# LSTM inputs of later steps merged into one float32r-part product per gate and sequence

## What was changed

The inputs of all later steps of a length (p = 2 and 3) become one product per gate and sequence, 340 and 384 columns wide, into the bank behind the first step's columns, from float32r parts of weights and hidden values. `states` then adds each step's state product to its columns. ScalarE makes the high parts (`high`), VectorE the low ones (`low`), which replaces `spread`. The merged product of a sequence stands in TensorE's queue right ahead of that sequence's first state products. The class statistics on VectorE are cut into pieces and put at other places, and the transposes of the fourth length read the strided windows.

```diff
+        LWi = sb("LWi", [P, 2, 2, N], F32R, at_r1)
+        LWp = {2: LWi[:, 0], 3: LWi[:, 1]}
+        runh, runl = zh, zl
...
+        def gate(u, gt, p, st=0):
+            a = st * NW[p] if p > 1 else 0
+            return ps[:, GATES * u + gt, a:a + NW[p]]
...
+            for p in LWp:
+                copy(LWp[p][:, 0, :], LW[:, p, 0, :], "lw_hi")
...
+                    def high(u, p):
+                        act.wait_ge(lstm["h"][u], STEP0[p])
+                        act.activation(later_runs(runh, u, p), later_windows(u, p), ACT.Copy)\
+                           .then_inc(s["r_hi"], 1)
                     between = 2 if st else 1
-                    gates(0, 0, GATES)
+                    gates(0, 0, 2)
+                    if p > 1 and st == 0:
+                        high(1, p)
+                    gates(0, 2, GATES)
                     gates(1, 0, between)
                     cell_tanh(0)
                     gates(1, between, GATES)
+                    if st == p and p in (1, 2):
+                        high(0, p + 1)
                     cell_tanh(1)
...
-                    def spread(u):
-                        dve.tensor_copy(runs[:, u, a:q + 1, 0:NW[q]],
...
+                    def low(u, p):
+                        dve.wait_ge(s["r_hi"], 2 * (p - 2) + u + 1)
+                        dve.tensor_tensor(later_runs(runl, u, p), later_windows(u, p),
+                                          later_runs(runh, u, p).bitcast(F32), ALU.subtract)\
+                           .then_inc(s["r_lo"], 1)
...
-                    if spreads:
-                        spread(0)
+                    if p > 1 and st == 0:
+                        low(1, p)
+                    if final and st == 2:
+                        class_moments(1)
                     new_state(1)
-                    if spreads:
-                        spread(1)
-                    if final and st < OWN:
-                        class_stats(st)
-                    if final and 0 < st <= OWN:
-                        class_shift(st - 1)
+                    if final and st == 0:
+                        class_stats(0)
+                        class_moments(0)
+                        class_epsilon(0)
+                    if final and st == 1:
+                        class_stats(1)
+                        class_shift(0)
+                    if final and st == 2:
+                        class_epsilon(1)
+                    if final and st == 3:
+                        class_shift(1)
+                    if st == p and p in (1, 2):
+                        low(0, p + 1)
...
-                        mm = turn(ps[:, GATES * u + 1, c * P:(c + 1) * P], runs[:, u, c, 0:P])
+                        mm = turn(ps[:, GATES * u + 1, c * P:(c + 1) * P], window(u, p, c))
...
+            def later_inputs(u, p):
+                n = NW[p]
+                pe.wait_ge(s["lw_lo"], p)
+                pe.wait_ge(s["r_lo"], 2 * (p - 2) + u + 1)
+                wh, wl = LWp[p][:, 0, :], LWp[p][:, 1, :]
+                for k, gt in enumerate((*FIRST, 1)):
+                    if gt != 1:
+                        pe.wait_ge(lstm["act"][u], gates_before(p, 0) + k + 1)
+                    elif p == SKIPS - 1:
+                        pe.wait_ge(s["z_sum"], u + 1)
+                    dst = ps[:, GATES * u + gt, n:(p + 1) * n]
+                    w = slice(gt * P, (gt + 1) * P)
+                    hi, lo = (v[:, u, 0:p * n] for v in (runh, runl))
+                    pe.matmul(dst, wh[:, w], hi, start=True, stop=False)
+                    pe.matmul(dst, wl[:, w], hi, start=False, stop=False)
+                    pe.matmul(dst, wh[:, w], lo, start=False, stop=True)
...
-                for st in range(1, p + 1):
+                if p == 1:
                     for u in range(OWN):
-                        inputs(u, p, st)
+                        inputs(u, 1, 1)
                     for u in range(OWN):
-                        states(u, p, st)
+                        states(u, 1, 1)
+                if p > 1:
+                    for u in range(OWN):
+                        later_inputs(u, p)
+                        states(u, p, 1)
+                    for st in range(2, p + 1):
+                        for u in range(OWN):
+                            states(u, p, st)
```

More of the change, by code:

```diff
@@ L55 @@
 LAST = 13
-LW_SPLIT = 4
 ROWPACK = {3: (0, 0), 2: (1, 0), 0: (1, 384), 1: (2, 0)}
@@ L247, in build @@
         s1b = ExitStack()
+        at_r1 = ExitStack()
+        LWi = sb("LWi", [P, 2, 2, N], F32R, at_r1)
+        at_r1.close()
         r1 = sb("r1", [P, 2, HT, N], F32, s1b)
@@ L293, in build @@
             t_lo t_cp t_bm t_bmc k_hi k_lo k_agg k_cp k_w0 k_h1 k_z k_zh k_zl k_h2 k_h3 k_h3l lw_b
-            ld_x3c z_tc z_sum z_tr z_st z_ag z_ve z_rs z_nb z_ap y_ap st_out""".split()
+            lw_hi lw_lo r_hi r_lo ld_x3c z_tc z_sum z_tr z_st z_ag z_ve z_rs z_nb z_ap y_ap st_out""".split()
         s = {n: sem(n) for n in S_NAMES}
@@ L299, in build @@
         lstm = {n: [sem(f"lstm_{n}{u}") for u in range(2)]
-                for n in ("mm", "act", "ig", "fc", "c", "tc", "h", "runs")}
+                for n in ("mm", "act", "ig", "fc", "c", "tc", "h")}
         def rows4(v):
@@ L329, in gates_before, with merged, later_windows, later_runs @@
             return len(ORDER) * (STEP0[p] + st) - (p + (st > 0))
-        def gate(u, gt, p):
-            return ps[:, GATES * u + gt, 0:NW[p]]
+        def merged(p, st):
+            return p > 1 and st > 0
+        def gate(u, gt, p, st=0):
+            a = st * NW[p] if p > 1 else 0
+            return ps[:, GATES * u + gt, a:a + NW[p]]
         def window(u, p, st):
             return H3[:, u, st:st + (NW[p] - 1) * (p + 1) + 1:p + 1]
-        def in_runs(p, st):
-            return p >= 2 and st > 0
+        def later_windows(u, p):
+            return H3[:, u, 0:NW[p] * (p + 1)].rearrange("p (n s) -> p s n", s=p + 1)[:, 1:, :]
+        def later_runs(v, u, p):
+            return v[:, u, 0:p * NW[p]].rearrange("p (s n) -> p s n", s=p)
         POWERBANK, FCBANK, BIASBANK, TURNBANK = (6, 6, 6, 1), (3, 4), (1, 2), (2, 4, 7, 0)
@@ L751, in _ @@
             act.wait_ge(s["ld_lstm"], 16 * SKIPS)
-            copy(LWh, LW[:, 0, 0, :], "w_split")
+            copy(LWh, LW[:, 0, 0, :], "lw_hi")
             for b in range(OWN):
@@ L781, in gates @@
                             act.wait_ge(lstm["mm"][u], gates_before(p, st) + k + 1)
-                            act.activation(ga[:, u, gt, 0:n], gate(u, gt, p), ACT.Tanh if gt == 2 else ACT.Sigmoid,
+                            act.activation(ga[:, u, gt, 0:n], gate(u, gt, p, st), ACT.Tanh if gt == 2 else ACT.Sigmoid,
                                            bias=lbias[:, p, gt:gt + 1]).then_inc(lstm["act"][u], 1)
@@ L1342, in _ @@
             third_low(1)
-            dve.wait_ge(s["w_split"], LW_SPLIT - 1)
-            sub(LWh, LWl, LW[:, 0, 0, :], "w_split")
+            dve.wait_ge(s["lw_hi"], 1)
+            sub(LWh, LWl, LW[:, 0, 0, :], "lw_lo")
+            for k, p in enumerate(LWp):
+                dve.wait_ge(s["lw_hi"], k + 2)
+                sub(LWp[p][:, 0, :], LWp[p][:, 1, :], LW[:, p, 0, :], "lw_lo")
             for b in range(OWN):
@@ L1382, in new_state @@
                                           tc[:, u, 0:n], ALU.mult).then_inc(lstm["h"][u], 1)
-                    def spread(u):
-                        q = p + 1
-                        a = 0 if q == SKIPS - 1 else 1
-                        dve.wait_ge(lstm["h"][u], done + 1)
-                        dve.tensor_copy(runs[:, u, a:q + 1, 0:NW[q]],
-                                        H3[:, u, 0:NW[q] * (q + 1)].rearrange("p (n s) -> p s n", s=q + 1)[:, a:, :])\
-                           .then_inc(lstm["runs"][u], 1)
+                    def low(u, p):
[3 more added lines that the diff above has]
+                           .then_inc(s["r_lo"], 1)
                     def class_sum(u):
@@ L1410, in class_stats, with class_moments @@
                         ins_.then_inc(s["z_st"], 1)
+                    def class_moments(u):
                         dve.wait_ge(s["z_st"], u + 1)
@@ L1415, in class_stats, with class_epsilon @@
                         ins_.then_inc(s["z_ag"], 1)
+                    def class_epsilon(u):
                         dve.wait_ge(s["z_ag"], u + 1)
@@ L1424, in class_shift @@
                                                  ALU.mult, ALU.mult).then_inc(s["z_nb"], 1)
-                    spreads = st == p and p in (1, 2)
                     final = p == SKIPS - 1
@@ L1857, in inputs @@
                 else:
-                    pe.wait_ge(s["w_split"], LW_SPLIT)
+                    pe.wait_ge(s["lw_lo"], 1)
                     pe.wait_ge(s["k_h3l"], u + 1)
@@ L1866, in product @@
                         return split(gate(u, gt, p), [(LWh[:, w], LWl[:, w], h3h[:, u, :], h3l[:, u, :])])
[L1867 to L1871, removed]
```

(16 more changed lines are left out.)

## The program it belongs to

```python
for p in range(1, MAX_SKIP + 1):
    nw = Tv // p
    wins = h[:, :nw * p, :].reshape(Bv * nw, p, Hd)
    last = _lstm_last(Wih[p - 1], Whh[p - 1], bih[p - 1], bhh[p - 1], wins)
    idx = jnp.arange(nw) * p + (p - 1)
    h = h.at[:, idx, :].set(last.reshape(Bv, nw, Hd))
...
def step(carry, x_t):
    h, c = carry
    g = x_t @ Wih.T + h @ Whh.T + bias
    i, f, gg, o = jnp.split(g, 4, axis=-1)
    c = jax.nn.sigmoid(f) * c + jax.nn.sigmoid(i) * jnp.tanh(gg)
    h = jax.nn.sigmoid(o) * jnp.tanh(c)
```

## The kernel as it stood

| | |
|---|---|
| time, median of 3 runs (lowest to highest) | 511.13 us (510.77 to 511.36) |
| the profiled execution's own time | 510.31 us |
| its span on the slowest core | 507.7 us |
| TensorE busy over the span | 492.1 us (97%) |
| VectorE busy over the span | 300.4 us (59%) |
| ScalarE busy over the span | 221.0 us (44%) |
| third length, first product to that of the fourth | 472.57 to 485.56 us |
| fourth length, first product to the first product on its result | 485.56 to 501.94 us |

### Its profile

The page is one execution under the profiler, slowest core; times in us unless marked ns, Lnnn a source line. Parts: engine busy times, 40 slices in busy tenths (PEclk is TensorE's granted clock), DMA queues, the critical chain, the costliest instruction groups (busy, mean ns, idle before and its releaser), DMA issues.

```text
span 507.7 us, 6569 instructions; the slowest of 8 cores (506.9 to 507.7 us)
## 1 busy us (share of the span) xinstructions
PE 492.1 (97%) x2354; PEld 409.9 (81%) x2354; DVE 300.4 (59%) x815; ACT 221.0 (44%) x461; POOL 36.8 (7%) x67
## 2 busy tenths in 40 slices
PE   6999999999999999999999999999999999999995
PEld 4788999899899898898998987788875456777884
DVE  5868545454565454654545678666666457833675
ACT  5633222212162121332222414675558965357764
POOL 0000000000120000300001101100001002200004
PEclk9999999999999999999999999999999999999999
DMA  8303122202102112022000000014003000010001
GB/s 212 101 17 67 42 43 41 43 1 43 41 1 44 40 41 44 0 43 41 0 2 0 1 0 2 1 27 140 1 1 103 0 1 2 1 43 0 1 0 42
DMA packets 15344, 16.17 MB, mean 32 GB/s; under 512 B 1104, under 2 KB 10960, under 8 KB 15312
## 3 DMA queue, kind: packets, MB, share of 16 engines
q1 hardware_dynamic: 15312, 15.76, 13.2%
HBM read 14.70 MB, written 0.52 MB: 30 GB/s over the span
## 4 chain that ended last, share of the span: by engine, by line
PE 87%; DVE 6%; ACT 3%; issue 1%; DMA 1%; POOL 1%; POOLq 0%; DVEq 0%; ACTq 0%
PE banks L1474 16%; PE banks L1475 16%; PE banks L1476 16%; PE banks L1716 5%; PE banks L1606 5%; PE banks L1608 5%; PE banks L1607 5%; PE banks L1503 4%; PE banks L1871 4%; ACT wide L782 2%; PE banks L1469 1%; PE banks L1756 1%; PE banks L1815 1%; PE banks L1896 1%; DMA early<-in_first 1%
## 5 line engine op out<-in xcount | busy, mean ns | idle before, releaser
L1476 PE MATMUL banks<-Eh,Vl 128*128 128x384 f32 x192 | 64.3, 335 | 0.0
L1474 PE MATMUL banks<-Eh,Vh 128*128 128x384 f32 x192 | 64.3, 335 | 0.0
L1475 PE MATMUL banks<-El,Vh 128*128 128x384 f32 x192 | 64.2, 335 | 0.0
L1476 PE MATMUL banks<-Mh,xl 128*128 128x512 f32 x128 | 50.1, 391 | 0.0
L1474 PE MATMUL banks<-Mh,xh 128*128 128x512 f32 x128 | 50.1, 391 | 0.0
L1475 PE MATMUL banks<-Ml,xh 128*128 128x512 f32 x128 | 50.0, 391 | 0.0
L985 DVE TENSOR_TENSOR S<-banks,Cb 128x256 f32<-128x256 f32 x64 | 27.1, 423 | 37.3 <-PE banks L1476 37.3
L496 ACT ACTIVATE S2h<-S 128x512 fp32r<-128x512 f32 (+1 forms) x19 | 10.7, 565 | 80.5 <-DVE xn L987 80.5
L558 ACT ACTIVATE xn<-xn,znm,zrs 128x128 f32<-128x128 f32 x64 | 26.4, 483 | 34.6 <-DVE znm L960 34.6
L496 ACT ACTIVATE Vh<-banks 128x512 fp32r<-128x512 f32 x32 | 19.1, 597 | 45.5 <-PE banks L1476 45.5
L801 DVE TENSOR_TENSOR Vl<-banks,Vh 128x512 fp32r<-128x512 f32 x32 | 22.1, 691 | 27.7 <-ACT Vh L496 27.7
(11 more groups left out here) (256 smaller groups left out, 1055.0 us busy)
## 6 DMA issues: line engine op xcount, KB each, us to landing
xs<-in_x SPq DMA_DIRECT2D x16, 256.0 KB, 2.7
xsT<-in_xT SPq DMA_DIRECT2D x16, 256.0 KB, 4.3
LW<-in_lw SPq DMA_DIRECT2D x4, 512.0 KB, 7.7
adj_rows<-in_adj SPq DMA_DIRECT2D x4, 256.0 KB, 4.6
adjT<-in_adjT SPq DMA_DIRECT2D x1, 1024.0 KB, 8.0
adjm<-in_adj SPq DMA_DIRECT2D x1, 1024.0 KB, 6.8
spare<-xn SPq DMA_DIRECT2D x16, 32.0 KB, 1.9
early<-in_later SPq DMA_DIRECT2D x1, 384.0 KB, 8.5
```

The source lines that it names most:

```text
L1474: pe.matmul(dst, lh, rh, start=(k == 0), stop=False)
L1475: pe.matmul(dst, lh, rl, start=False, stop=False)
L1476: mm = pe.matmul(dst, ll, rh, start=False, stop=(k == len(pairs) - 1))
```

## Expected

TensorE was taken to set the pace, only just, in the third and fourth length, with little of its 3 us saving reaching the end; +0.3 +0.6 +0.7 -0.9 = +0.7 us on 511.13 gave 511.8 us, between 509.6 and 513.2.

## Timing with the edit

The kernel needs nearly the same time, 0.22% more.

The kernel takes 511.47 us after the change (median) against 510.63 us before, measured beside it, 22 runs each. The ratio is 1.0022 with a 95% interval of 1.0016 to 1.0028, so the change costs 0.22%, about 1.1 us. The medians are over all 22 runs, the ratio over the fast runs alone (19 and 20), without those of a second, slower state in which cores of a die show a lower granted clock.

A forecast was written before the change was run, and what follows sets the result against it.

The forecast's parts named there:

- several terms of the sum: Third length +0.3 us, later start of the fourth +0.6, its first recurrent step +0.7, its middle step -0.9: +0.7 us.
- TensorE saves about 3 us in the two lengths: Third and fourth length: some 11 us of input blocks removed, 3.7 and 4.1 us of part products added.
- the forecast's own prices for a block: Eight input products of one step: about 2.4 us at 170 windows (third length), 2.2 us at 128 (fourth).
- The middle step of the fourth length: Fourth length: falls from 4.4 to about 3.5 us, since the class statistics still sit between on VectorE.
- the first recurrent step: Fourth length: 0.7 us worse, as the second sequence's merged product and its two gates on ScalarE delay the first sequence.
- a start 0.6 us later: Fourth length: a start 0.6 us later, counted as +0.6 us in the sum.
- The last step of the fourth length: Without inputs behind its state products, it still takes 2.8 us to that sequence's next product; queued activations take 1.7 us.
- not 0.3: Third length: a net 0.3 us longer.
- the added splits of the weights: Splits of weights and hidden values were thought to fall into idle time of ScalarE and VectorE; no term in the sum.

## Afterwards

### Why the prediction was right, and where its steps were wrong

**The direction and the size.** The forecast was 511.8 us, 0.7 us over the 511.13 us known then, with almost equal chances for a time within 0.2% (0.40) and for one over 0.2% longer (0.38). The kernel takes 511.47 us, and the ratio 1.0022 (1.0016 to 1.0028) puts it about 1.1 us behind the kernel before. That the size came so near is in part luck: several terms of the sum were off or missing, as told below, and the two lengths and the end after them grew by 1.50 us in the profile, about twice the forecast, while the time outside the span shrank by 0.8 us, for which the forecast has no term.

**The main cause.** Merging takes input products off TensorE, 2.3 us of them in the third and fourth length. But it also takes them out from between the steps, where TensorE worked on them while ScalarE and VectorE made the next state, and puts all of them ahead of the third step's state products, where TensorE has to finish them before it goes on. TensorE's busy time in the two lengths fell by 0.83 us, and its time not busy rose by 1.90 us; 2.5 us of waits for a new state are there that were not there before. Both lengths together grew by 1.07 us, the third, which has no class statistics, as much as the fourth. One run shows both halves. With two of the three part products left out, the third length fell by 2.47 us for 2.48 us of products, and the fourth by 2.24 for 2.77: ahead of the third step's state products they stand on the path, in the third length one for one. In the same run the steps behind took 3.58, 3.50 and 3.18 us, as in the changed kernel (3.58, 3.50 and 3.17): there the input products were no longer the limit, and saving more of them can't shorten these steps.

**TensorE saves about 3 us in the two lengths: mis-sized.** The forecast scaled the part products of 340 and 384 columns from wider ones, to 0.15 and 0.17 us; they took 0.155 and 0.173. But the merged blocks, with their starts, took 4.03 us in the third and 4.36 us in the fourth length instead of the 3.7 and 4.1 forecast, and the blocks of before had taken about 4.7 and 6.0 us, 10.7 together, where the forecast's own prices for a block give 11.4: 2.3 us saved, not 3.

**The middle step of the fourth length, from the third step's state products to the fourth's, falls from 4.4 to about 3.5 us: right.** It took 3.50 us. The class statistic of 0.67 us on VectorE is still in its chain, as forecast: there VectorE starts on the first sequence's cell 0.98 us after the gates begin (497.59 and 498.57), while it is 0.64 us in the last step (501.10 and 501.74).

**In the fourth length the first recurrent step, from the second step's state products to the third's, gets worse by 0.7 us, beside a start 0.6 us later: right in the size of the step, too high for the start, and wrong in part of the reason.** They were 0.67 and 0.36 us. The reason given had two parts: the second sequence's merged product stands between the two sequences' state products, and ScalarE's queue takes two gates of the second sequence ahead of the first one's cell tanh. The queue is the small part: with that order turned round, a core at full clock gained 0.21 and 0.19 us in the two lengths. ScalarE did wait in its queue order: in the third length a tanh whose cell was ready at 480.34 us was issued at 482.14. The Trainium skill, page "TensorE: Matmul & The Clock Gate", section "Architectural detail: the array is 16× 32×32, not 1× 128×128", says that ScalarE's and VectorE's queues are strictly first in, first out. This trace agrees, with those 1.8 us. That the product stands between the two sequences' states costs nothing by itself: with both products ahead of both states the lengths were 0.10 and 0.22 us longer. What is left is that the second sequence's state products start only behind both merged products (at 495.12 us in the fourth length, 8.62 us after its start). With the tanh order turned round, TensorE no longer waited for the first sequence there, but 0.80 us for the next state of the second.

**The last step of the fourth length, from its state products to the first product on their result, stays at 2.8 us: wrong.** It took 3.17 us, and the third length's last step 3.58 instead of 3.14. The step of before was taken as what a step costs without inputs, but its start had been held back by input products until the second sequence had caught up. Without them the first sequence's state products start early, and their gates wait in ScalarE's queue for the second sequence's tanh: 0.86 us between state products and gates instead of 0.43. In two runs in which part products were put back ahead of the last state products, the last step of the fourth length took 2.79 and 2.80 us again, and that of the third, where it was tried, 3.17. This is also why the third length lost 0.54 us and not 0.3.

**The end, from the first product on the last state to the end of the span, was left out: a missing term of 0.43 us.** The diff also moves the last class statistic of the second sequence behind the last state. GpSimd, which had ended its normalisation inside the fourth length before, then did 1.3 us of it in front of the last reciprocal roots. With that statistic alone put back ahead, the end fell from 6.19 to 5.86 us, against 5.76 before the change; from the product on the second sequence's last state it was 4.44 us, as before.

**What stays open.** The three stretches add up to 1.50 us, and the interval of the ratio to 0.8 to 1.4 us. In the two profiled executions the spans differ by 1.9 us and the times by 1.09 us: what lies outside the slowest core's span was 2.6 us before and 1.8 us after. It was 1.75 to 1.84 us in all 22 runs of the changed kernel, and 1.9 to 3.6 us in the 35 runs of the kernel before that were taken beside the experiments. So 0.8 us of the longer span doesn't appear in the time; the cause stays open. The third length also begins later, by 0.6 us in the median of the eight cores. Whether the added splits of the weights, which the forecast took for free, cost that was not tried.

### What to carry to other kernels

In a recurrence, work that doesn't depend on the state may be on the busiest engine's books and still be useful where it stands: it fills the time in which the other engines make the next state. Before merging such work to the front, estimate from the trace how long a step takes without it, with all sequences in the queues, and count as gained only what the step of now takes beyond that. A step that happens to have no such work behind it isn't yet that measure, if its start was held back by such work. And read every small move in a diff for what it releases on another engine: one statistic of 0.15 us, moved behind the last state, cost 0.3 to 0.4 us at the end.

### What the runs showed of the hardware

A float32r product with its own weights had a floor in these runs: start to start it took 0.227 us at 512 columns, 0.173 to 0.176 at 384, 0.155 at 340 and 0.118 at 256, but 0.111 us at 170 and at 128 alike, at full granted clock. The Trainium skill, page "TensorE: Matmul & The Clock Gate", section "LDWEIGHTS (loading the stationary operand)", gives the time of a weight load in nanoseconds as the number of weight columns divided by 1.2; for 128 columns that is an estimate of 107 ns. The measured floor of 0.111 us is close to it, and the profile counts as many weight loads as products (2322 of each). Whether the load is the cause was not tried.

The granted clock fell inside the last steps of the recurrence in one of these kernels, that with the first sequence's tanh taken first: on three of eight cores of one execution it went from 2.4 to 1.2 GHz after two idle times of 0.8 and 1.0 us around a burst of 1.16 us, and on the slowest core sixteen rows of state products then took 3.65 us instead of some 2.3. The other five cores had the same idle times and kept 2.4 GHz; what decides between them isn't shown. The changed kernel's profile stayed at full clock there, with idle times of 0.57, 0.16, 1.02 and 0.17 us.
